# Counting a graph's edges tile by tile between the first projection's matmuls

## The diff under test

Whether every edge lies in its expected range is worked out from the edges' keys before any count, so the sum of the counts falls away. CT is cleared and filled with the self loops first, and each chunk's accumulation starts with a matmul that brings CT's part into PSUM. x's transposes, head 0's projection and the first 70 edge tiles are interleaved node tile by node tile; the other 100 edge tiles are counted ten at a time together with W1's second split, the mask transposes and the maxima. ScalarE instead of VectorE normalises x; W1's first two heads are loaded whole; head 0's projection takes the transposed x from SBUF in order; head 1's projection stands as a whole behind the masks, with other numbers of v2 sums and attention steps beside its tiles.

```diff
+    EC = NE // NC
     MARGIN = 250
     KC = NT * DC
     SP = 512
-    KA = ET + 1
-    assert ET % 2 == 0 and KC <= SP
-    reach = [(max(0, c * DC * NE // N - MARGIN) // T, min(ET, -(-((c + 1) * DC * NE // N + MARGIN) // T)))
+    assert ET % 2 == 0 and KC <= SP and EC * NC == NE
+    met = [[c for c in range(NC) if -EC - MARGIN < c * EC - t * T < T + MARGIN] for t in range(ET)]
+    reach = [(min(t for t in range(ET) if c in met[t]), max(t for t in range(ET) if c in met[t]) + 1)
              for c in range(NC)]
-    met = [[c for c in range(NC) if reach[c][0] <= t < reach[c][1]] for t in range(ET)]
     assert all(1 <= len(m) <= 2 for m in met)
-    TOTAL = NE
+    assert all(reach[c][0] >= reach[c - 3][1] for c in range(3, NC))
+    TOTAL = 2 * NE
     PIECES = [(0, 2), (2, 5), (5, NT)]
-    OLP = -(-KA // NT)
-    Q0 = 7
-    XF = PIECES[2][0]
-    T0 = 24
-    assert T0 <= min(2 * OLP, reach[4][0])
+    STATS = [(0, 2), (2, 5), (5, 7), (7, NT)]
...
-        PJ_STEPS = [[0, 0, 0, 0, 2, 2, 2, 2, 2, 2], [1] * NT, [1] * NT]
+        CNT_A = [0, 6, 8, 8, 8, 8, 8, 8, 8, 8]
+        CNT_B = [10] * NT
+        DIF_0, DIF_A, DIF_B = 8, [9, 8, 9, 8, 9, 9, 8, 9, 8, 9], [8, 9, 8, 17, 8, 9, 8, 9, 0, 0]
+        assert sum(CNT_A + CNT_B) == ET == DIF_0 + sum(DIF_A + DIF_B)
+        SUM_A = [sum(CNT_A[:i]) for i in range(NT + 1)]
+        SUM_B = [SUM_A[NT] + sum(CNT_B[:i]) for i in range(NT + 1)]
+        STAT_AT = {0: 1, 2: 2, 4: 3}
+
+        def masks_at(k):
+
+            def ready(j):
+                last = reach[-(-T * (j + 1) // DC) - 1][1]
+                return max(j, min(q for q in range(NT + 1) if SUM_B[q] >= last))
+
+            return [j for j in range(NT) if ready(j) == k]
+
+        def chunks_at(lo, hi):
+
+            return [c for c in range(NC) if lo < reach[c][1] <= hi]
+
+        PJ_STEPS = [[0, 0, 0, 2, 2, 2, 2, 2, 2, 2], [1] * NT, [1] * NT]
...
-        V2_H = [0, 1, 1, 2, 1, 2, 1, 2, 2, 2]
-        V2_H1 = [0, 0, 0, 3, 1, 1, 1, 1, 1, 1]
+        V2_B = [1] * NT
+        V2_H1 = [4, 2, 2, 2, 2, 2, 2, 2, 2, 2]
...
+                if n == 0:
+                    sp.dma_start(W1F[:, :, :], W1[:, 0:C].rearrange("(k p) c -> p k c", p=128)).then_inc(s_wst[0], 16)
...
+            for i in range(2):
+                store_xt(i)
+            sp.wait_ge(s_wl, KD)
+            sp.dma_start(W1F[:, :, :], W1[:, C:2 * C].rearrange("(k p) c -> p k c", p=128)).then_inc(s_wst[0], 16)
+            for i in range(2, NT):
...
             def deviation(n):
-                a, b = PIECES[n]
+                a, b = STATS[n]
                 act.wait_ge(s_var, n + 1)
                 A(SD[:, a:b], MV1[:, a:b, 1], ACT.Sqrt).then_inc(s_sd, 1)
 
-            def differences(q):
-                if q == 0:
-                    act.wait_ge(s_slo, 1)
-                a, b = OLP * q, min(OLP * (q + 1), KA)
-                for t in range(a, b):
-                    ins = A(OL[:, t, :], iot[:, :], ACT.Identity, bias=SLO[:, t:t + 1], scale=-1.0)
-                ins.then_inc(s_od, 1)
-
-            deviation(0)
-            differences(0)
-            deviation(1)
+            def normalise(n):
+                act.wait_ge(s_ms1, n + 1)
+                for i in range(*STATS[n]):
+                    A(XA[:, i, :], XA[:, i, :], ACT.Identity, bias=MS1[:, i:i + 1], scale=SD[:, i:i + 1]
+                      ).then_inc(s_xn, 1)
+
+            subtracted = [0]
+
+            def differences(n):
+                if subtracted[0] == 0:
+                    act.wait_ge(s_keys, 2)
+                for t in range(subtracted[0], subtracted[0] + n):
+                    A(OL[:, t, :], iot[:, :], ACT.Identity, bias=SLO[:, t:t + 1], scale=-1.0).then_inc(s_od, 1)
+                subtracted[0] += n
...
+            def xt_hi(i):
                 act.wait_ge(s_xT, i + 1)
                 if i >= 3:
                     act.wait_ge(s_xts[i % 3], 16 * (i // 3))
-                b = 6 - 2 * (i % 2)
-                A(XTR[:, i % 3, 0].rearrange("p (a k) n -> p a (k n)", a=2), PS[:, b:b + 2, 0:375],
-                  ACT.Copy).then_inc(s_xth, 1)
-                if 4 <= i < 4 + KD:
-                    w1_hi(0, (i - 4,))
+                    act.wait_ge(s_proj, i - 2)
+                A(XTR[:, i % 3, 0].rearrange("p (a k) n -> p a (k n)", a=2), PS[:, 4:6, 0:375], ACT.Copy
+                  ).then_inc(s_xth, 1)
+
+            def keep(c):
+                act.wait_ge(s_cm, reach[c][1])
+                A(CT[:, :, c * DC:c * DC + DC], PS[0:T, c % 3, 0:KC].rearrange("p (i n) -> p i n", n=DC), ACT.Copy
+                  ).then_inc(s_ce, 1)
+
+            def mask(j):
+                act.wait_ge(s_mt, j + 1)
+                if j >= 2:
+                    act.wait_ge(s_ms[j % 2], 32 * (j // 2))
+                    act.wait_ge(s_mu, j - 1)
+                A(MSK[:, j % 2, :].rearrange("p (a i n) -> p a i n", a=2, n=T), blocks16(PH, T, 4),
+                  ACT.Relu, bias=big[:, :], scale=NEG).then_inc(s_mm, 1)
+
+            act.wait_ge(s_const, 10)
+            A(ZZ[:, 0:1], onesf[:, 0:1], ACT.Sqrt)
+            differences(DIF_0)
+            deviation(0)
+            normalise(0)
+            xt_hi(0)
+            w1_hi(0, range(KD))
             for i in range(NT):
-                h_hi(0, i)
-                if 1 <= i <= 5:
-                    differences(i + 1)
-            w1_hi(1, range(KD))
-
-            for q in range(7, 9):
-                differences(q)
-            for c in range(NC):
-                if c == 3:
-                    differences(9)
-                act.wait_ge(s_cm, reach[c][1])
-                A(CT[:, :, c * DC:c * DC + DC], PS[0:T, c % 4, 0:KC].rearrange("p (i n) -> p i n", n=DC), ACT.Copy,
-                  accum_out=CS[:, c:c + 1]).then_inc(s_ce, 1)
+                for c in chunks_at(SUM_A[max(i - 1, 0)], SUM_A[i]):
+                    keep(c)
+                if i + 1 < NT:
+                    xt_hi(i + 1)
+                if i:
+                    h_hi(0, i - 1)
+                differences(DIF_A[i])
+                if i in STAT_AT:
+                    deviation(STAT_AT[i])
+                    normalise(STAT_AT[i])
+            h_hi(0, NT - 1)
+            for c in chunks_at(SUM_A[NT - 1], SUM_A[NT]):
+                keep(c)
+            for k in range(NT):
+                if k < KD:
+                    w1_hi(1, (k,))
+                differences(DIF_B[k])
+                for c in chunks_at(SUM_B[k], SUM_B[k + 1]):
+                    keep(c)
+                for j in masks_at(k):
+                    mask(j)
+            for j in masks_at(NT):
+                mask(j)
...
+            link(V.memset(CT[:, :, :], 0.0))
...
+            link(V.scalar_tensor_tensor(EF[:, 0, :], EG[:, 1, :], float(EC), LIN[:, :, :].rearrange("q a p -> q (a p)"),
+                                        ALU.mult, ALU.subtract))
+            V.tensor_scalar(EF[:, 1, :], EF[:, 0, :], float(-EC - MARGIN), None, ALU.is_gt, ALU.add,
+                            accum_out=FS[:, 0:1]).then_inc(s_cs, 1)
+            dve.wait_ge(s_cs, 1)
+            V.tensor_scalar(EF[:, 1, :], EF[:, 0, :], float(T + MARGIN), None, ALU.is_lt, ALU.add,
+                            accum_out=FS[:, 1:2]).then_inc(s_cs, 1)
...
-            def piece(n):
-                a, b = PIECES[n]
-                dve.wait_ge(s_x[n], 32)
+            def stats(n):
+                a, b = STATS[n]
+                dve.wait_ge(s_x[min(n, len(PIECES) - 1)], 32)
                 norm(XA, BS1, MV1, range(a, b), n + 1)
-                for i in range(a, b):
-                    V.tensor_scalar(XA[:, i, :], XA[:, i, :], MV1[:, i, 0:1], SD[:, i:i + 1], ALU.subtract,
-                                    ALU.mult).then_inc(s_xn, 1)
+                V.scalar_tensor_tensor(MS1[:, a:b], MV1[:, a:b, 0], -1.0, SD[:, a:b], ALU.mult, ALU.mult
+                                       ).then_inc(s_ms1, 1)
...
+            stats(0)
             dve.wait_ge(s_once, 2)
-            V.tensor_copy(flag[:, :], PS[:, 7, 0:1]).then_inc(s_cs, 1)
-            dve.wait_ge(s_cs, 2)
+            V.tensor_copy(flag[:, :], PS[:, 6, 0:1]).then_inc(s_cs, 1)
+            dve.wait_ge(s_cs, 3)
...
+            xt_lo(0)
+            w1_lo(0, range(KD))
+            for i in range(NT):
+                pair_onehots(CNT_A[i])
+                if i + 1 < NT:
+                    xt_lo(i + 1)
+                if i:
+                    h_lo(0, i - 1)
+                if i in STAT_AT:
+                    stats(STAT_AT[i])
+            h_lo(0, NT - 1)
...
-            v2_sums(2)
-            for j in range(NT):
-                chain_max(0, j)
-                if j % 3 == 2:
-                    h_lo(1, j // 3)
+            for k in range(NT):
+                pair_onehots(CNT_B[k])
+                if k < KD:
+                    w1_lo(1, (k,))
+                if k == 0:
+                    chain_row(0)
+                else:
+                    for j in masks_at(k - 1):
```

(193 more changed lines are left out.)

129 lines of the change are left out of this document (34 added, 95 removed).

## The program it belongs to

```python
def _gat_layer(x, src, dst, W, a_src, a_dst, bias, concat):
    h = (x @ W).reshape(N, H, C)                    # layer 1: 768 -> 4 heads x 512
    al_s = jnp.einsum('nhc,hc->nh', h, a_src)
    al_d = jnp.einsum('nhc,hc->nh', h, a_dst)
    e = jax.nn.leaky_relu(al_s[src] + al_d[dst], NEG_SLOPE)
    m = jax.ops.segment_max(e, dst, num_segments=N)
    ex = jnp.exp(e - m[dst])
    denom = jax.ops.segment_sum(ex, dst, num_segments=N)
    alpha = ex / (denom[dst] + 1e-16)
    out = jax.ops.segment_sum(h[src] * alpha[:, :, None], dst, num_segments=N)
    ...
src = jnp.concatenate([edge_index[0], loops])       # self loops added
dst = jnp.concatenate([edge_index[1], loops])
h = jax.nn.elu(_gat_layer(x, src, dst, W1, att_src1, att_dst1, b1, concat=True))
out = _gat_layer(h, src, dst, W2, att_src2, att_dst2, b2, concat=False)
...
x = x + gnn(_layernorm(x))
x = x + ffn(_layernorm(x))
```

## Where the time went without the edit

| Stretch of the span | TensorE busy | VectorE busy | ScalarE busy | granted clock |
|---|---|---|---|---|
| 40 to 60 us, end of x's transposes | 11.23 | 15.83 | 6.71 | 0.65 |
| 80 to 100 us, head 0 projected | 13.52 | 15.45 | 17.83 | 1.00 |
| 120 to 140 us, before the counts | 7.80 | 8.27 | 16.61 | 0.54 |
| 160 to 180 us, counts | 17.46 | 20.00 | 4.75 | 1.00 |
| 200 to 220 us, masks and maxima | 17.77 | 16.68 | 12.94 | 0.92 |
| 240 to 260 us, head 1 projected | 13.96 | 17.20 | 11.54 | 0.91 |

### Its profile

The page is one execution under the profiler, slowest core; times in us unless marked ns, Lnnn a source line. Parts: engine busy times, 40 slices in busy tenths (PEclk is TensorE's granted clock), DMA queues, the critical chain, the costliest instruction groups (busy, mean ns, idle before and its releaser), DMA issues.

```text
span 1414.2 us, 18321 instructions
## 1 busy us (share of the span) xinstructions
PE 1249.2 (88%) x7084; PEld 816.2 (58%) x7084; DVE 895.3 (63%) x1764; ACT 604.5 (43%) x1122; POOL 162.4 (11%) x144
## 2 busy tenths in 40 slices
PE   3773987678799899989989999999999889999996
PEld 2441554334454455444557888888854756666664
DVE  6675987898987898789854556244577623333340
ACT  4275233555743574278731355000331134444441
POOL 1000000000000000000000000500010644444422
PEclk9796998898899899999998999999799989999999
DMA  8443015133413531330165410611400277767622
GB/s 205 164 137 128 23 56 164 28 101 107 122 55 101 136 99 50 90 103 23 52 207 164 141 59 30 179 63 34 138 19 1 75 237 190 190 175 180 168 61 30
DMA packets 71010, 151.56 MB, mean 107 GB/s; under 512 B 10789, under 2 KB 34853, under 8 KB 70298
## 3 DMA queue, kind: packets, MB, share of 16 engines
q1 hardware_dynamic: 64267, 133.13, 31.3%
q0 software_dynamic: 6656, 17.26, 6.3%
HBM read 117.78 MB, written 34.59 MB: 108 GB/s over the span
## 4 chain that ended last, share of the span: by engine, by line
PE 56%; DVE 20%; ACT 9%; issue 5%; DMA 5%; SPq 2%; POOL 2%; POOLq 0%; DVEq 0%; ACTq 0%
PE PS L1692 42%; PE PS L1820 9%; DVE sb L1236 3%; DVE sb L1331 3%; ACT sb L870 3%; DVE sb L1352 2%; DMA sb<-aa_d 2%; PE PS L1815 2%; DVE sb L1208 1%; DVE sb L1261 1%; SPq L500 1%; DVE sb L1367 1%; DMA sb<-in_L_gnn_W_dram 1%; DVE sb L1360 1%; DVE sb L1405 1%
## 5 line engine op out<-in xcount | busy, mean ns | idle before, releaser
L1692 PE MATMUL PS<-sb,sb 128*125 128x384 f16 (+8 forms) x4404 | 789.4, 340 | 47.1 <-DVE sb L1213 25.2
L1692 PEld LDWEIGHTS PS<-sb,sb 128*125 128x125 f16 (+3 forms) x4404 | 545.4, 130 | 277.9 <-issue 62.9
L1820 PE MATMUL PS<-sb,sb 125*128 125x375 f16 (+1 forms) x1440 | 267.0, 347 | 0.0
L1820 PEld LDWEIGHTS PS<-sb,sb 125*128 125x128 f16 x1440 | 141.9, 99 | 122.4 <-issue 13.8
L935 ACT ACTIVATE sb<-sb 125x375 f32<-125x375 f32 (+1 forms) x150 | 81.5, 544 | 125.0 <-DVE sb L1352 124.6
L1536 DVE SCALAR_TENSOR_TENSOR sb<-sb,sb 128x2304 f16<-128x2304 f32 x27 | 68.8, 2557 | 87.8 <-ACT sb L1067 87.8
L778 POOL TENSOR_TENSOR sb<-sb,sb 125x768 f32<-125x768 f32 x10 | 18.0, 1838 | 895.0 <-DMA sb<-in_x_dram 895.0
L1352 DVE SCALAR_TENSOR_TENSOR sb<-sb,sb,sb 125x375 f32<-125x375 f32 (+1 forms) x150 | 95.3, 637 | 11.3 <-ACT sb L929 11.3
L929 ACT ACTIVATE sb<-sb,sb 125x375 f32<-125x375 f32 (+1 forms) x150 | 93.7, 628 | 7.7 <-DMA sb<-aa_d 7.7
L1722 PE MATMUL PS<-sb,sb 125*125 125x500 f16 x286 | 69.0, 398 | 30.7 <-DVE sb L1236 22.2
L1367 DVE TENSOR_TENSOR sb<-sb,sb 125x375 f16<-125x375 f32 (+1 forms) x150 | 87.8, 585 | 0.1
(11 more groups left out here) (182 smaller groups left out, 1048.9 us busy)
## 6 DMA issues: line engine op xcount, KB each, us to landing
sb<-in_L_ffn_w_dram SPq DMA_DIRECT2D x24, 1152.0 KB, 5.7
sb<-xt_d SPq DMA_DIRECT2D x37, 375.0 KB, 3.9
sb<-in_L_gnn_W_dram SPq DMA_DIRECT2D x32, 384.0 KB, 4.8
sb<-mask_d SPq DMA_DIRECT2D x20, 546.9 KB
sb<-h_d SPq DMA_DIRECT2D x10, 1000.0 KB, 6.1
h_d<-sb SPq DMA_DIRECT2D x16, 375.0 KB, 4.7
sb<-aa_d SPq DMA_DIRECT2D x5, 1093.8 KB
sb<-in_L_gnn_W_dram SPq DMA_DIRECT2D x18, 256.0 KB, 4.5
```

The source lines that it names most:

```text
L1692: ins = M(out_, lhs(a), rhs(b), start=first and a + b == 0, stop=last and a == 1)
L1820: ins = M(PS[:, t, 0:n], hb[:, i, pa, 128 * c:128 * c + 128], P[:, i, pb, lo:lo + n], start=i == 0 and pa + pb == 0, stop=i == NT - 1 and ...
```

## On the chip

Change in run time: -3.4%.

The changed kernel takes 1367.5 us (median of 4 runs, 1366.13 to 1367.69) against 1415.4 before: ratio 0.9658, 95% interval 0.9639 to 0.9678. It is 47.8 us faster where 19 were forecast (1396, with a range down to 1383).

The account below looks back on a forecast made before the run. Stage order, not a full engine, was taken as the bound: projection from 24 us (TensorE) until 114, remaining counts (VectorE) until 187, then tail and head 1's projection until 258 against 279; about 20 us gained, 1396 us, range 1383 to 1411.

Parts of the forecast that it names:

- the order matters more than the work: Before the attention at 279 us no engine is full for long; VectorE, the busiest, works about 211 of 280 us.
- The projection starts at about 24 us: Head 0's projection starts once two tiles of x and W1 have landed, at about 24 us instead of 57.
- Projection with 70 tiles: TensorE's projection of ten tiles at 4.66 us, transposes and 70 edge tiles: 89 us, until about 114 us.
- The 14 us for the transposes: TensorE's transposes in the first projection stage, 14 us of its 89 us.
- The counting term: Counting 70 of 170 edge tiles on TensorE during head 0's projection, 0.41 x 69 = 28 us.
- The other 100 tiles: VectorE-bound counts behind the projection, with maxima, v2 sums, W1's low halves and tables: 69 us, with stalls 73, until 187.
- Tail 5 us: The last mask and the shifts, after the counts and before head 1's projection, cost 5 us.
- head 1's projection 66 us: Three tiles with eight v2 sums, 15 us, six at 8.3 us, 50 us, one wait more; attention at about 258.
- The rest is unchanged: The kernel from the first attention on stays as it was, so about 20 us are gained.
- The strongest way to the other side: Clearing CT and edge check take 10 us, handshakes of 20 steps 30 us more: about 1435 us; slower had chance 0.09.
- my own theory: Attention starts after VectorE's 210 us of work plus its idle time; the gain is idle time removed in several places.

## Afterwards

### Why the prediction was wrong, though its direction was right

The cause of the gain: stages that stood one behind the other now overlap, so the engines stand idle less before the first attention, which starts 43.1 us earlier (236.1 us instead of 279.2); the kernel takes 47.8 us less. With three of the overlaps taken out together (counts beside the projection, the start on the first tiles of x, masks beside the counts) the kernel took 1401.6 us, so they carry 34.1 of the 47.8. That the order matters more than the work was forecast, and it is right; the prediction failed in the size of two terms, told below.

The idle time is counted here on VectorE, the busiest engine. It does the same work until the attention in both kernels (210.2 and 209.5 us busy), and its idle time fell from 69.0 to 26.6 us, 42.4 of the 43.1. This is a measure and not yet a mechanism: the start is always busy plus idle time, and TensorE's idle time fell too, from 92.3 to 55.3 us. Which engine sets the pace changes by stage: TensorE in the interleaved one (74.2 of 75.0 us busy), VectorE in the counts behind it (61.4 of 62.7). What isn't given is that VectorE's work stays in every kernel and that the time follows the start of the attention:

| Kernel | attention starts at, us | VectorE busy until then | idle | time, us |
|---|---|---|---|---|
| before | 279.2 | 210.2 | 69.0 | 1415.4 |
| changed | 236.1 | 209.5 | 26.6 | 1367.5 |
| changed, all counts behind head 0's projection | 251.3 | 210.0 | 41.3 | 1381.4 |
| changed, x normalised whole before the projection, W1 behind x | 250.0 | 211.1 | 38.9 | 1382.8 |
| changed, all masks behind the counts | 248.4 | 210.1 | 38.3 | 1379.0 |
| changed, these three together | 271.3 | 210.6 | 60.7 | 1401.6 |
| changed, head 1's W1 loaded after head 0's projection | 243.6 | 209.4 | 34.2 | 1375.9 |
| changed, VectorE normalises x | 240.5 | 214.9 | 25.6 | 1372.7 |

No single part carries it. Putting all counts behind head 0's projection costs 13.9 us by itself, normalising all of x before it (with W1 loaded behind x) 15.3, putting all masks behind the counts 11.4; the three together put the attention back by 35.2 of the 43.1 us. Loading head 1's weights late puts it back by 7.5 us on the changed kernel. So each of these four, undone by itself, brings back 7.6 to 14.7 us in which VectorE had nothing to do.

What the 7.9 us are that the three together leave is open. The late load is about as large, but it was measured with counts and masks in their new places. Another candidate stands in the kernel before: ScalarE made the differences from which the edge tiles' source tables come in blocks of 18, in order between the high halves of projected tiles, and 36 in one go ahead of the counts. Two pieces of the chain of work that ended last (start, duration, line):

```profile
68.79 5.20 ACT sb L870 x18
122.25 10.42 ACT sb L870 x36
```

Five such blocks of 5.2 us and the last one are 36.5 us of that chain. VectorE waited behind the five for a projected tile's high half, 8.5 us in all, and behind the last one for the counting matmuls, 8.1 us: 16.6 of its 69.0 us of idle time. The changed kernel makes them mostly eight or nine at a time, and its chain has no piece of them as long as 1 us. Every experiment kept that, so no run shows what it is worth by itself.

The Trainium skill, in "Perfetto Trace Analysis", section "Identifying the Most-Contended Engine", says that the engine with the highest occupancy is to be optimised first, where TensorE is judged by its share of peak operations or its weight loads rather than by its matmul time. The trace agrees that in the kernel before this is VectorE, taken over the whole stretch (210 us of 279; TensorE's weight loads 113, its matmuls 187). The gain came with the same work on it.

Point by point:

- *The projection starts at about 24 us.* Right: 23.6.
- *Projection with 70 tiles: 89 us of TensorE.* Too long; this is the first step that failed. It took 75.0 us. I took 4.66 us for a tile's projection from a run of four tiles, 18.65 us, whose granted clock was 0.50 in its first 4.7 us and 0.84 on average; this slow start was charged to every tile. The 14 us for the transposes were busy time too, and half of them ran at a granted clock of 0.50 (six took 1.48 us at 53.33, and 0.83 at 28.00, at 1.00). In the interleaved stage the granted clock was 1.00, that is 2.4 GHz: only the first tile is slow (6.43 us until the next work), a later tile's projection lasts 4.05 us and the next work starts 3.88 after its start, a tile's transposes advance by 0.64 us. The projections took 41.4 us instead of 46.6 and the transposes of the eight tiles that fall in the stage 5.1 instead of 14. The counting term (28 us) was right: 75.0 less these two leaves 28.5.
- *The other 100 tiles: 69 us, with stalls 73.* Too long, and the second step that failed: 62.7 us. For a maximum and a v2 sum I added up durations and the reads of their accumulators (1.53 and 1.03 us), but the next operation starts 1.37 and 0.88 us after them. Two of the ten maxima fell in the tail, VectorE had only 1.3 us of idle time in the stage (62.7 less 61.4 busy) where 4 were allowed, and the tables' 0.35 us each was right (ten in 3.46).
- *Tail 5 us, head 1's projection 66 us.* About right: 6.8 and 68.0. The pace of 8.3 us a tile came out as 8.28 (203.40 to 211.68).
- *The rest is unchanged.* Not quite: head 0's attention took 86.1 us, 91.2 before. TensorE's wait there for the low halves of the attention weights, from VectorE, fell from 13.5 us to 2.2, and a wait of 4.9 us for the next head's shifts came up, 6.4 less together. Two more steps of attention weights are made beside the projection now (14 instead of 12). That fits; no run tested it.
- *The strongest way to the other side*, 40 us more for clearing CT, the edge check and fine handshakes, didn't come: the projection started on time, and the stages with the handshakes were shorter than forecast. The clearing took 5.27 us from 2.18 us on, of which 2.7 lie behind the time at which VectorE used to start on the edges (4.82). The Trainium skill, in "VectorE: DVE Perf Modes", section "Zero memsets can be issued as uint32 (trn2)", says that a zero memset of 2-byte elements can go as half as many 4-byte ones at one a cycle. The trace agrees as to the halving: the row has 6250 uint32 for 12,500 float16. It doesn't bear out the rate as far as the rows tell: 0.84 ns each is less than the 1.04 ns per element that lie between a maximum over 1250 elements and a v2 sum over 768 (1.45 and 0.95 us), an estimate that takes one element a cycle for those two. The measured 5.27 us decides.

The sum of the misses: 0.4 (start), 15 (first stage), 10.3 (second), less 1.8 and 2 (tail, head 1) is 21.9 us, what lies between the forecast start of the attention, 258, and 236.1. With 5.1 us from head 0's attention this is 27 of the 28.5 us by which the forecast of 1396 missed; the other 1.5 are open.

One more thing of my own theory fell. I had expected that putting the counts behind the projection would cost 1 to 5 us, since VectorE's work only moves; it cost 13.9: the projection stage without counts still lasts 56 us, with VectorE idle for 19.2 of them, and the counts took 8 us more than worked out. Work moved out of a stage shortens it only as far as the other engines let it.

What it is worth that ScalarE and no longer VectorE normalises x stays open: with VectorE doing it the kernel took 1372.7 us (1366.3 to 1373.8), the times leave 0 to 6 us, and only one profiled run shows the attention 4.4 us later.

### What to carry to other kernels

Where stages of one dependency chain have different limits, add up the busiest engine's work until the next fixed point and look for its idle stretches: here what the change gave was in those gaps. They were filled by letting stages overlap tile by tile, by loading the next weights as soon as their buffer is free, and by starting on the first piece of the input. Look too at what the idle engine waits behind: a long block of another engine's work for later, placed in front of what is needed now, shows on the chain. Price a reordered stage by the spacing of starts in a dense stretch at the clock that it will have, not by durations or busy sums out of a stage that was stalling; my first mis-sized term came from a slow stretch, the second from durations. An edit's worth measured by itself isn't the sum's: three edits of 13.9, 15.3 and 11.4 us were worth 34.1 together.

### What the runs showed of the hardware that was not expected

- The granted clock was low in stretches with gaps: 0.57 in the hand-over before (1.5 us of matmuls in 25.8), and 0.61 with all masks behind the counts (16.8 in 30.5), where a mask's ten transposes last 1.30 us instead of 0.73 to 0.77; it was 1.00 in the interleaved stage (74.2 in 75.0).
- A granted clock of 1.00 at the very start is not to be taken at its word. The profile of the changed kernel gives it from 0 us on, with TensorE busy for 5.1 of the first 23.6 us, but six transposes take 1.48 us at 20.11, as in the kernel before at 0.50, and 0.80 from 30 us on; the first tile's projection takes 6.59 us and a later one 4.05.
- An accumulator read (0.08 us) took no place of its own on VectorE where the next operation didn't wait for it: at 117.19 and 118.07 both start together. Where the kernel waits for the result, at 11.05, the next operation starts behind it, at 11.16.
